# Gated attention: decay, scores and value products four slots behind the front in place of six, tail regrouped

### What does this kernel compute?

```python
        def _mlstm_forward(q, k, v, Wi, bi, Wf, bf, ln_scale):
            b, s, e = q.shape
            nh = Wi.shape[1]
            dh = e // nh
            x = jnp.concatenate([q, k, v], axis=-1)
            ig = (x @ Wi + bi).transpose(0, 2, 1)[..., None]
            fg = (x @ Wf + bf).transpose(0, 2, 1)[..., None]
            split = lambda t: t.reshape(b, s, nh, dh).transpose(0, 2, 1, 3)
            qh, kh, vh = (split(q), split(k), split(v))
            log_f = jax.nn.log_sigmoid(fg)
            log_f_cum = jnp.concatenate([jnp.zeros((b, nh, 1, 1), q.dtype), jnp.cumsum(log_f, axis=2)], axis=2)
            fg_mat = log_f_cum - jnp.transpose(log_f_cum, (0, 1, 3, 2))
            ltr = jnp.tril(jnp.ones((s, s), dtype=bool))
            log_fg = jnp.where(ltr, fg_mat[:, :, 1:, 1:], -jnp.inf)
            log_D = log_fg + jnp.transpose(ig, (0, 1, 3, 2))
            max_log_D = jnp.max(log_D, axis=-1, keepdims=True)
            D = jnp.exp(log_D - max_log_D)
            qk = jnp.einsum('bhsd,bhtd->bhst', qh, kh) / jnp.sqrt(jnp.asarray(dh, q.dtype))
            C = qk * D
            normalizer = jnp.maximum(jnp.abs(C.sum(-1, keepdims=True)), jnp.exp(-max_log_D))
            Cn = C / (normalizer + EPS)
            h = jnp.einsum('bhst,bhtd->bhsd', Cn, vh)
            mu = h.mean(-1, keepdims=True)
            var = ((h - mu) ** 2).mean(-1, keepdims=True)
            hn = (h - mu) * jax.lax.rsqrt(var + EPS)
            hn = hn * ln_scale.reshape(1, nh, 1, dh)
            return hn.transpose(0, 2, 1, 3).reshape(b, s, e)
        return _mlstm_forward(q, k, v, Wi, bi, Wf, bf, ln_scale)
...
x = x + _L1_xattn_ref(_layernorm(x, axis=-1), ctx_2048, ctx_2048, L1_xattn_Wi, L1_xattn_bi, L1_xattn_Wf, L1_xattn_bf, L1_xattn_ln_scale)
```

### What does the change do?

The products and the weighing of a tile come two slots earlier against the front: decay at n = tile + 4, weighing at n = tile + 5. The tail moves with them: the centring of a group goes from i = 0 to i = 3 of the slot group before, the normaliser (tail_below) and the variance to i = 0, and tw has second copies of three columns for odd groups. The values of group g are placed in slot i = 3 of g itself, before the gates of g + 1 are copied, and SyncE issues the context rows ahead of the decay rows. The copies of the constants into R and LT stand behind the running maximum of group 0, so the transfers into LT wait for them. GT and rest share one tile, with one more wait.

```diff
@@ -1063,7 +1063,8 @@
         heads.s_taken = heads.weighted
         WZ, WC, WV_ = (s.sb(x, [P, KC, NG2]) for x in ("WZ", "WC", "WV"))
         gbias = s.sb("gbias", [NG2, 1])
-        GT = s.sb("GT", [NG2, G * P])
+        work = s.sb("work", [GH, G * P])
+        GT, rest = work[0:NG2], work[:].rearrange("p (n c t) -> p n c t", n=2, c=2)
         lscale = s.sb("lscale", [P, D])
         tri = s.sb("tri", [P, P])
         one = s.sb("one", [P, 1])
@@ -1074,14 +1075,13 @@
         cum, mx = s.sb("cum", [P, 3, G, NH]), s.sb("mx", [P, 3, G, NH])
         a = s.sb("a", [P, G, NH])
         pair = s.sb("pair", [GH, 3, P])
-        rest = s.sb("rest", [GH, 2, 2, P])
         parts = s.sb("parts", [GH, 2, 3, P], BF16)
         rbase, lbase = s.sb("rbase", [P, HC, L], BF16), s.sb("lbase", [P, 2, L], BF16)
         R = s.sb("R", [P, 2, G, KC, HC, L], BF16)
         LT = s.sb("LT", [P, 2, G, KC, 2, L], BF16)
         OG = s.sb("OG", [P, 2, G, NH, VW])
         cen = s.sb("cen", [P, 2, G, NH, DH])
-        tw = s.sb("tw", [P, 11, G, NH])
+        tw = s.sb("tw", [P, 14, G, NH])
         psA = s.ps("psA", [P, 2, HC * L])
         psG = s.ps("psG", [P, 512])
         (w_in, ready, wc_steps, kx_set, v_in, z_turned, q_taken, gated, f_steps, f_exp, f_ln, summed, a_turned,
@@ -1095,7 +1095,7 @@
         READY = 15
         FPER, PPER, CPER, VPER, SPER = 6, 4, 4, 9, 6
         ROWS_IN = 16 * 5
-        SLOTS = T + 15
+        SLOTS = T + 16
 
         def is_group(g):
             return 0 <= g < NG
@@ -1136,6 +1136,8 @@
                     sp.wait_ge(rows_out, g * 16 + 16)
                     if g > 1:
                         sp.wait_ge(decayed, (g - 1) * G)
+                    if g == 0:
+                        sp.wait_ge(const_set, 2)
                     for p in range(3):
                         sp.dma_start(LT[MX_ROW + p * HC:MX_ROW + (p + 1) * HC, w].rearrange(
                             "h j c u t -> h (j c) (u t)"), rows_dram[w, 1, p].rearrange(
@@ -1160,11 +1162,12 @@
                 keys(0, 0)
                 keys(0, 1)
                 for g in range(NG):
+                    if g > 0:
+                        sp.wait_ge(v_copied, g * 2)
+                        rows_of_context(g)
                     decay_rows(g)
                     if g > 0:
                         keys(g, 0)
-                        sp.wait_ge(v_copied, g * 2)
-                        rows_of_context(g)
                         keys(g, 1)
 
             @block.gpsimd
@@ -1279,8 +1282,8 @@
                     step(v.scalar_tensor_tensor(tw[:, 4], S, -1.0, S, ALU.mult, ALU.max))
                     step(v.tensor_tensor(tw[:, 4], tw[:, 4], tw[:, 3], ALU.max))
                     step(v.tensor_scalar(tw[:, 4], tw[:, 4], 1e-6, None, ALU.add))
-                    step(v.reciprocal(tw[:, 5], tw[:, 4]))
-                    step(v.tensor_tensor(tw[:, 8], tw[:, 5], tw[:, 5], ALU.mult))
+                    step(v.reciprocal(tw[:, 5 + 6 * (g % 2)], tw[:, 4]))
+                    step(v.tensor_tensor(tw[:, 8], tw[:, 5 + 6 * (g % 2)], tw[:, 5 + 6 * (g % 2)], ALU.mult))
 
                 def tail_variance(g):
                     step = Steps(dve, v_steps, VPER, g)
@@ -1289,17 +1292,17 @@
                     step(v.tensor_reduce(tw[:, 9], OG[:, g % 2, :, :, 0:DH], AX.X, ALU.add))
                     step(v.tensor_tensor(tw[:, 10], tw[:, 8], tw[:, 9], ALU.mult))
                     step(v.tensor_scalar(tw[:, 1], tw[:, 10], 1.0 / DH, None, ALU.mult))
-                    step(v.tensor_scalar(tw[:, 6], tw[:, 1], 1e-6, None, ALU.add))
+                    step(v.tensor_scalar(tw[:, 6 + 6 * (g % 2)], tw[:, 1], 1e-6, None, ALU.add))
                     step.end()
 
                 def tail_scale(g):
                     step = Steps(dve, s_steps, SPER, g)
                     dve.wait_ge(r_done, g + 1)
-                    step(v.tensor_tensor(tw[:, 4], tw[:, 7], tw[:, 7], ALU.mult))
-                    step(v.tensor_tensor(tw[:, 4], tw[:, 4], tw[:, 6], ALU.mult))
+                    step(v.tensor_tensor(tw[:, 4], tw[:, 7 + 6 * (g % 2)], tw[:, 7 + 6 * (g % 2)], ALU.mult))
+                    step(v.tensor_tensor(tw[:, 4], tw[:, 4], tw[:, 6 + 6 * (g % 2)], ALU.mult))
                     step(v.tensor_scalar(tw[:, 4], tw[:, 4], -0.5, 1.5, ALU.mult, ALU.add))
-                    step(v.tensor_tensor(tw[:, 9], tw[:, 4], tw[:, 7], ALU.mult))
-                    step(v.tensor_tensor(tw[:, 8], tw[:, 9], tw[:, 5], ALU.mult))
+                    step(v.tensor_tensor(tw[:, 9], tw[:, 4], tw[:, 7 + 6 * (g % 2)], ALU.mult))
+                    step(v.tensor_tensor(tw[:, 8], tw[:, 9], tw[:, 5 + 6 * (g % 2)], ALU.mult))
                     step(v.tensor_tensor(cen[:, g % 2], cen[:, g % 2], spread(tw[:, 8], 3, DH), ALU.mult))
                     step.end()
                     flat = cen[:, g % 2].rearrange("p j h d -> p j (h d)")
@@ -1313,34 +1316,37 @@
                 norm.normalise(dve, 0, Z)
                 dve.wait_ge(w_in, 144)
                 v.tensor_tensor(WC[:], WC[:], WV_[:], ALU.add).then_inc(wc_steps, 1)
-                dve.wait_ge(ready, READY)
-                v.tensor_copy(R[:].rearrange("p w j c h t -> p (w j c) (h t)"),
-                              spread(rbase[:].rearrange("p h t -> p (h t)"), 1, 2 * G * KC)).then_inc(const_set, 1)
-                v.tensor_copy(LT[:].rearrange("p w j c u t -> p (w j c) (u t)"),
-                              spread(lbase[:].rearrange("p u t -> p (u t)"), 1, 2 * G * KC)).then_inc(const_set, 1)
                 for n in range(SLOTS):
                     g, i = at(n)
                     if i == 0:
                         if is_group(g):
                             front_gates(g)
-                        if is_tile(n - 7):
-                            weigh(n - 7)
+                        if is_tile(n - 5):
+                            weigh(n - 5)
+                        if is_group(g - 3):
+                            tail_below(g - 3)
                         if is_group(g):
                             front_logs(g)
                         if is_group(g - 3):
-                            tail_centre(g - 3)
+                            tail_variance(g - 3)
                     if i == 1:
                         if is_group(g):
                             front_sums(g)
-                        if is_tile(n - 7):
-                            weigh(n - 7)
+                        if is_tile(n - 5):
+                            weigh(n - 5)
                         if is_group(g + 1):
                             norm.take_stats(dve, g + 1)
                         if is_group(g):
                             running_maximum(g)
+                        if g == 0:
+                            dve.wait_ge(ready, READY)
+                            v.tensor_copy(R[:].rearrange("p w j c h t -> p (w j c) (h t)"),
+                                          spread(rbase[:].rearrange("p h t -> p (h t)"), 1, 2 * G * KC)).then_inc(const_set, 1)
+                            v.tensor_copy(LT[:].rearrange("p w j c u t -> p (w j c) (u t)"),
+                                          spread(lbase[:].rearrange("p u t -> p (u t)"), 1, 2 * G * KC)).then_inc(const_set, 1)
                     if i == 2:
-                        if is_tile(n - 7):
-                            weigh(n - 7)
+                        if is_tile(n - 5):
+                            weigh(n - 5)
                         if is_group(g):
                             take_maximum(g)
                         if is_group(g + 1):
@@ -1350,12 +1356,10 @@
                         if is_group(g - 4):
                             tail_scale(g - 4)
                     if i == 3:
-                        if is_group(g - 3):
-                            tail_below(g - 3)
-                        if is_tile(n - 7):
-                            weigh(n - 7)
-                        if is_group(g - 3):
-                            tail_variance(g - 3)
+                        if is_tile(n - 5):
+                            weigh(n - 5)
+                        if is_group(g - 2):
+                            tail_centre(g - 2)
 
             @block.tensor
             def _(pe):
@@ -1424,7 +1428,7 @@
                 turn_gates(0)
                 for n in range(SLOTS):
                     g, i = at(n)
-                    t = n - 6
+                    t = n - 4
                     if is_tile(t):
                         decay(t)
                     if is_group(g) and g > 0 and i == 0:
@@ -1465,6 +1469,8 @@
 
                 def copy_gates(g):
                     act.wait_ge(gated, g + 1)
+                    if g > 0:
+                        act.wait_ge(split, g)
                     if g == 0:
                         act.wait_ge(w_in, 144)
                     sc.activation(GT[:], psG[0:NG2, :], ACT.Identity, bias=gbias[:, 0:1]).then_inc(g_taken, 1)
@@ -1499,10 +1505,11 @@
                             act.wait_ge(ready, READY)
```

(13 more changed lines are left out.)

### What did one profiled run look like?

The page is one execution under the profiler, slowest core; times in us unless marked ns, Lnnn a source line. Parts: engine busy times, 40 slices in busy tenths (PEclk is TensorE's granted clock), DMA queues, the critical chain, the costliest instruction groups (busy, mean ns, idle before and its releaser), DMA issues. The chain is left out here.

```text
span 2093.8 us, 33634 instructions
## 1 busy us (share of the span) xinstructions
PE 1423.5 (68%) x11186; PEld 871.1 (42%) x11186; DVE 1382.9 (66%) x2946; ACT 1120.2 (54%) x1552; POOL 498.2 (24%) x903
## 2 busy tenths in 40 slices
PE   3339999999569965988616666368998836675111
PEld 3315555555357742444411333235555522443010
DVE  6647878878244533587667999435565557874896
ACT  4517777777411213665527889523343426886454
POOL 4412233333310032111013343100101011211663
PEclk9999999999879986999855667679999958887555
DMA  5653555555310002333110000011101030000111
GB/s 168 203 123 76 127 128 128 134 127 133 69 46 0 0 5 40 67 66 67 37 64 1 0 1 0 26 31 27 36 24 37 12 106 1 1 1 9 42 50 41
DMA packets 100486, 118.01 MB, mean 56 GB/s; under 512 B 33825, under 2 KB 86249, under 8 KB 95757
## 3 DMA queue, kind: packets, MB, share of 16 engines
q1 hardware_dynamic: 100364, 116.48, 22.1%
HBM read 80.07 MB, written 22.88 MB: 49 GB/s over the span
## 5 line engine op out<-in xcount | busy, mean ns | idle before, releaser
L610 DVE TENSOR_REDUCE ratt_nmax<-ratt_psS 128x2 f32<-128x512 f32 x512 | 318.1, 683 | 95.7 <-PE ratt_psS L502 95.4
L576 ACT ACTIVATE ratt_E<-ratt_psT 128x1024 f32<-128x1024 f32 x256 | 255.0, 1023 | 108.7 <-PE ratt_psT L524 108.7
L502 PE MATMUL ratt_psS<-ratt_K,ratt_Q 72*128 72x256 bf16 x1024 | 204.1, 283 | 42.0 <-DMA ratt_K<-context_parts 36.8
L524 PE MATMUL ratt_psT<-ratt_Q,ratt_K 75*128 75x256 bf16 x1024 | 195.8, 275 | 4.9 <-DMA ratt_Q<-ratt_rows 4.6
L537 PE MATMUL ratt_psO<-ratt_E,ratt_V 128*32 128x256 f32 x2048 | 137.9, 387 | 0.7 <-ACT ratt_E L576 0.7
L502 PEld LDWEIGHTS ratt_psS<-ratt_K,ratt_Q 72*128 72x128 bf16 x1024 | 80.0, 99 | 138.2 <-issue 65.4
L524 PEld LDWEIGHTS ratt_psT<-ratt_Q,ratt_K 75*128 75x128 bf16 x1024 | 99.4, 98 | 22.7 <-DMA ratt_Q<-ratt_rows 5.0
L3388 PE MATMUL final_psT<-final_identh,final_Z 128*128 128x128 f16 x64 | 8.2, 310 | 110.7 <-ACT final_Z L3422 110.7
L1008 PE MATMUL gatt_psS<-heads_KX,gatt_QT 128*64 128x512 f32 x256 | 68.2, 657 | 12.2 <-DMA heads_KX<-all_CT 12.2
L2415 DVE TENSOR_REDUCE satt_mx<-satt_psS 128x16 f32<-128x1024 f32 x32 | 39.0, 1219 | 56.4 <-PE satt_psS L1008 56.4
L2190 PE MATMUL nffn_psH<-nffn_W,nffn_QT 128*128 128x512 bf16 x128 | 55.8, 585 | 29.1 <-ACT nffn_H L2269 20.3
(11 more groups left out here) (472 smaller groups left out, 3706.9 us busy)
## 6 DMA issues: line engine op xcount, KB each, us to landing
ratt_Q<-z_parts SPq DMA_DIRECT2D x32, 576.0 KB
ratt_K<-context_parts SPq DMA_DIRECT2D x96, 192.0 KB
gatt_V<-in_ctx_dram SPq DMA_DIRECT2D x16, 512.0 KB, 6.1
z_parts<-prep_ZS SPq DMA_DIRECT2D x48, 128.0 KB, 2.6
context_parts<-prep_CS SPq DMA_DIRECT2D x48, 128.0 KB, 2.3
head_sums<-ratt_O SPq DMA_DIRECT2D x64, 72.0 KB
all_X<-in_x_dram SPq DMA_DIRECT2D x8, 512.0 KB
prep_C<-in_ctx_dram SPq DMA_DIRECT2D x8, 512.0 KB
```

The costliest lines, as they stand in the source:

```text
L502: mm = nc.tensor.matmul(psS[:, RING[h], c * D:(c + 1) * D], Q9[0:R, buf, h, k % 2, c * P:(c + 1) * P], K9[0:R, buf, h, k % 2, :], start=Tr ...
L524: mm = nc.tensor.matmul(psT[:, p % 2, e, c, :], K9[0:RM, buf, h, u, c * P:(c + 1) * P], Q9[0:RM, buf, h, u, :], start=True, stop=True)
L576: nc.scalar.activation(E[:, 2 * b + p // 2, 2 * (p % 2):2 * (p % 2) + 2], psT[:, p % 2], ACT.Exp, scale=SCALE).then_inc(exped, 1)
L610: nc.vector.tensor_reduce(nmax[:, k % 2, h, :], psS[:, RING[h]].rearrange("p (c t) -> p c t", c=2), AX.X, ALU.max, negate=True).then_inc(m ...
```

### How long did it take before?

| what | value |
|---|---|
| time, median of 3 runs | 2098.03 us |
| profiled execution: its own time, its span | 2095.7 us, 2093.8 us |
| busy in the span: PE, DVE, ACT, POOL | 1423.5, 1382.9, 1120.2, 498.2 us |
| from 820 to 1034 us (214 us): PE, DVE, ACT, POOL busy | 184.32, 136.70, 133.39, 21.62 us |
| granted TensorE clock there, and from 800 to 820 us | 0.94, 0.59 |
| first decay product, last weighing of scores (start) | 817.42, 1033.60 us |
| last step of the stage (start, length) | 1060.76, 1.23 us |
| PE's idle time before score products, until keys had landed | 12.2 us in 6 waits |
| copy of the constants into R on VectorE (start, length) | 777.30, 5.90 us |
| GpSimd's two fills of 64x128 in VB (start, length) | 781.10, 2.36; 783.52, 0.77 us |
| SyncE's last issue for group 1's decay rows (start, length), its next (keys) | 819.75, 1.46; 833.62 us |

### What was expected?

The prediction took the queue issuing transfers, not an engine or pipeline depth, to bound the gated attention. Its gains and losses summed to 1.5 us off 2098, giving 2096.5 us, range 2084 to 2107.

### What happened to the run time?

Slower: a run takes 1.4% more time than it did.

The changed kernel takes 2124.51 us (median of 4 runs, 2123.92 to 2127.08) against 2095.3 us for the kernel before (median of 4 runs, 2091.5 to 2098.66). The ratio is 1.0142, with an interval from 1.0119 to 1.0166: slower, by 29 us or 1.4%.

What follows compares the result with a forecast made beforehand.

Steps and rivals of the forecast that it cites:

- the queue, not an engine, sets the pace of the stage: Gated attention: the queue issuing transfers binds, busy 27.7 us of the 28.2 us between one group's decay rows and the next.
- a group costs nothing more: Steady state of the gated attention: per group nothing gained or lost, since the queue sets the pace with the same transfers.
- the first tile would not come earlier: Start of gated attention: first decay product waits for rows sent after 20.65 us of keys; the nearer front gains nothing.
- moving the 5.90 us copy of constants out of GpSimd's fills gives 1.6 us: Start of the stage: 1.6 us gained, as one fill took 2.36 us beside the copy and 0.77 us without.
- group 1's decay rows ahead of the first refilled keys cost 2.1 us: Group 1: its decay rows (5.1 us) precede the first refilled keys, the queue's pause ending about 2.1 us too soon: lost.
- value rows which are there earlier save about 1 us near the end: Near the end of the stage: earlier value rows save about 1 us of a wait of 1.50 us.
- the regrouped tail saves 1 us net: End of the stage: the regrouped tail hides most of the last scale's 1.96 us wait, 1 us net.
- The rival named in the forecast: Gates turned behind tile 4g's scores: loop 2 us over the queue's round in six groups, ending at 2109 us; slower given 0.12.

### Why was the prediction wrong?

The forecast was 2096.5 us and no difference; measured were 2124.51 us and a ratio of 1.0142. The main cause: in SyncE's queue the change issues a group's context rows (two transfers of 0.5 MB) just ahead of the 96 KB of decay rows that go out to DRAM, where they used to stand between the two halves of the keys (32 small transfers a group). SyncE waits for that write before it reads the rows back, and it now waits up to 6.6 us in place of 1.8, while its queue sets the pace of the stage. With only that order undone the kernel took 2100.3 us (ratio 1.0011, 0.9995 to 1.0027); with only that order put into the kernel before, it took 2128.05 us (1.0164), though there up to 14.7 us come with values that this kernel places late.

Point by point:

- That the queue, not an engine, sets the pace of the stage: held. With one of the two context transfers ahead of the write, the wait was 2.32 us longer on average than with none, and a group's round 2.25 us longer. TensorE's granted clock fell in the rounds of the changed kernel (0.88, before 0.95), but the queue waited for no engine there.
- That a group costs nothing more, since the change gives the queue the same transfers: this step failed. The issues did cost the same (21.68 us for a group's keys after, 10.84 and 10.42 before). But the queue's round holds a wait besides its issues, and how long that wait is depends on what was issued just ahead. The forecast put the write, its wait and the read-back together as 5.1 us in both orders, though the kernel before shows them apart: write at 856.92, read-back from 859.35. With the new order write and read-back took 8.95 us (861.53 to 870.48). From group 2 to group 7 the stage lost 19.2 us, and 23.8 us with its two ends.
- That the first tile would not come earlier although the front is two slots nearer: held. The first decay product ran at 817.58 us against 817.42 (1.4 us earlier by the stage's own start, which the next point explains), both behind about 21 us of keys in the queue.
- That moving the 5.90 us copy of constants out of GpSimd's fills gives 1.6 us: about right at the first product, by a reading that was off. The forecast took the shorter fill, 0.77 us, as one without a copy beside it; VectorE's smaller copy of constants (783.11, 0.90 us) stood beside it. Without either, the two fills fell from 2.36 and 0.77 us to 0.33 each. The queue's first context rows, with the keys behind them, started 2.47 us earlier in the stage (23.81 us after its first issue, then 21.34), and 1.4 us of it were left at the first decay product.
- That group 1's decay rows ahead of the first refilled keys cost 2.1 us: too small. Those keys started 3.9 us later in the stage, in spite of the 1.4 us gained, so 5.3 us in this place. To group 2's decay rows the loss was 3.05 us; the 0.9 us between are keys whose issues took less (20.93 us for both halves, before 10.70 and 11.06). The context rows gave nothing back there, since they only moved from between these keys to behind them. With the order of the context rows undone, group 2's decay rows were still 2.2 us later in the stage than before.
- That value rows which are there earlier save about 1 us near the end: did not come. ScalarE's waits for them grew from 4.7 us in 2 to 15.0 us in 6. With the context rows issued between the keys there were none.
- That the regrouped tail saves 1 us net: nearly. From the end of the last weighing to the end of the last addition it took 26.91 us before and 26.11 after (0.8 us less), and the last scale's wait of 1.96 us is gone.
- The rival named in the forecast, a loop from the first scores of a group over the gates to GpSimd's split, would have needed about 2 us a round. It did not bind: SyncE waited for the split once, in group 1, and without the order of the context rows the round was 27.90 us, no longer than before.

The forecast's balance of the other terms was 1.5 us less, and with the order undone the stage is 1.5 us shorter (297.40 us against 298.94). That is luck. The parts were +2.2 us to group 2's decay rows (forecast +0.5), -1.1 us over five rounds (forecast nothing) and -2.6 us behind them (forecast -2), and of the last about 1.35 us are context rows that were issued a group earlier in that kernel. The range of 2084 to 2107 us did not reach even the 2109 us of the forecast's own rival, and nothing in it stood for a transfer that waits behind another.

The Trainium skill, page "DMA: Bandwidth & Descriptors", section "Queues, rings and completion order", says that descriptors on an engine are consumed in ring order. The trace is in line with it: the write of 96 KB lands 2.4 us after its issue when small transfers stand ahead of it, and 6.4 us after (both medians) when 1 MB does. The section "Anatomy of one DMA — SWDGE (gpsimd) path" of that page, on transfers that GpSimd issues, puts most of a transfer's fixed cost of about 2.0 us on its completion and not on its issue. Those of this stage are issued by SyncE; the 1.8 us that it waits with nothing large ahead, after an issue of 0.65 us, are of that size.

Not separated is whether the write waits because it stands behind the context rows in the same queue, or because all queues share the DMA engines; no run issued the context rows from another queue. Nor is it separated whether the bytes or the number of the transfers ahead count, since both were halved together.

### What carries over to other kernels?

Where an engine issues a transfer and then waits for it, what stands just ahead in its queue belongs to the price of that wait. Before moving a transfer, look for the waits in the issuing engine's own timeline and put large transfers behind the read-back, ahead of many small issues, so that they have landed before the next such wait. And where one queue issues, or waits for its own write, for 27.7 us of a round of 28.1, a shorter pipeline cannot help: count the queue's issues and its waits before counting slots.

### What did the runs show of the hardware?

The write's time from issue to landing rises with what was issued just ahead of it, about evenly: median 2.4 us with none, 4.6 us with 0.5 MB and 6.4 us with 1 MB. These are the rows of the transfers (size, median us to landing) of the kernel before, of the one with one transfer ahead, and of the changed one:

```profile
decay_rows<-gatt_parts SPq DMA_DIRECT2D x8, 96.0 KB, 2.4
```

```profile
decay_rows<-gatt_parts SPq DMA_DIRECT2D x8, 96.0 KB, 4.6
```

```profile
decay_rows<-gatt_parts SPq DMA_DIRECT2D x8, 96.0 KB, 6.4
```

That is some 4 us for 1 MB of context rows, issued only 1.44 us ahead; each of their two transfers lands a median 5.9 us after its own issue. So a write from SBUF to DRAM pays for reads into SBUF that were issued just ahead of it.

VectorE's copy of the constants took 5.90 us beside GpSimd's fills and 2.29 us behind the running maximum. There GpSimd's operations beside it were longer instead (2.23 us for the first cast of the split, 0.39 us in the kernel before), and the fills that it left were shorter. VectorE's timeline of the changed kernel:

```profile
791.26 2.29 DVE L1343 COPY gatt_R<-gatt_rbase 128x8192 bf16<-128x8192 bf16 x1
```

GpSimd's timeline, the two fills and then the time of that copy:

```profile
782.67 0.33 POOL L981 MEMSET heads_VB<- 64x128 f32 x1
783.05 0.33 POOL L982 MEMSET heads_VB<- 64x128 f32 x1
...
790.60 2.99 POOL L680 TENSOR_TENSOR gatt_rstd<-gatt_veps,gatt_mhalf 128x4 f32<-128x4 f32 x1
791.58 2.23 POOL L1204 CAST gatt_parts<-gatt_pair 64x256 bf16<-64x256 f32 x1
```

So here operations of these two engines were longer when they stood side by side, now one engine's and now the other's: the length of one read from such a place need not be its length elsewhere. Why is not shown by these runs.
